# Statistics of the modulation input taken in the expert stage, and the first steps of the layer stage moved into its end

**Profile.** One profiled execution on the slowest core, in us unless ns is written; L12 is line 12 of the kernel. 1 busy time (PEld: TensorE's weight loads), 2 busy tenths in 40 slices (PEclk: granted clock), 3 DMA queues, 4 the chain that ended last, 5 costly groups with the idle time before them and its releaser, 6 DMA issues.

```text
span 1304.7 us, 25433 instructions
## 1 busy us (share of the span) xinstructions
PE 1182.5 (91%) x7753; PEld 977.5 (75%) x7753; DVE 1005.4 (77%) x2940; ACT 934.6 (72%) x2296; POOL 503.9 (39%) x669
## 2 busy tenths in 40 slices
PE   4999978999999999999488999999868998899997
PEld 2899867888888888888267778888756666778886
DVE  4788857777777778777689999999867887677675
ACT  1356426888888888898257789888848988566665
POOL 1455523232332323333544332222255651245555
PEclk7899979999999999999789999999988999999999
DMA  8000003212221122122100000000000000000000
GB/s 296 4 10 10 10 3 145 45 44 44 40 41 43 46 41 45 41 51 50 31 14 17 15 13 2 4 8 10 8 22 18 18 14 2 2 13 26 13 23 23
DMA packets 42614, 42.45 MB, mean 33 GB/s; under 512 B 4320, under 2 KB 41440, under 8 KB 42096
## 3 DMA queue, kind: packets, MB, share of 16 engines
q1 hardware_dynamic: 42480, 40.82, 11.9%
HBM read 38.48 MB, written 2.33 MB: 31 GB/s over the span
## 4 chain that ended last, share of the span: by engine, by line
PE 64%; DVE 13%; issue 11%; POOL 6%; ACT 5%; DMA 1%; POOLq 0%; DVEq 0%; ACTq 0%; SPq 0%
PE bank L261 13%; PE bank L262 12%; PE bank L263 12%; PE bank L1265 4%; PE bank L1644 4%; PE bank L1198 2%; POOL w_b L662 2%; DVE w_d L1782 2%; PE bank L1210 2%; PE bank L333 2%; PE bank L1221 2%; DVE st L288 1%; PE bank L1275 1%; DVE xn L325 1%; ACT w_a L1664 1%
## 5 line engine op out<-in xcount | busy, mean ns | idle before, releaser
L1052 DVE TENSOR_TENSOR lo_b<-w_ab,hi_b 128x512 fp32r<-128x512 f32 x256 | 212.3, 836 | 101.3 <-ACT hi_b L926 100.7
L925 ACT ACTIVATE w_ab<-bank,pb 128x512 f32<-128x512 f32 x256 | 176.7, 690 | 53.2 <-PE bank L263 39.4
L1088 POOL TENSOR_TENSOR summed_b<-summed_b,w_b 128x512 f32<-128x512 f32 x56 | 94.2, 1683 | 217.5 <-DVE w_b L1045 217.5
L926 ACT ACTIVATE hi_b<-bank,pb 128x512 fp32r<-128x512 f32 x256 | 175.1, 684 | 0.0
L309 POOL TENSOR_TENSOR ve<-mv,epsilons 128x2 f32<-128x2 f32 x128 | 28.9, 226 | 266.5 <-DVE mv L292 266.2
L1999 POOL TENSOR_TENSOR w_a<-w_a 128x512 f32<-128x512 f32 x64 | 83.2, 1299 | 84.9 <-ACT w_a L1738 84.4
L261 PE MATMUL bank<-xp_hi,w_hi 128*128 128x512 f32 x256 | 114.0, 445 | 0.0
L261 PE MATMUL bank<-hi_b,w_hi 128*128 128x512 f32 x256 | 100.9, 394 | 0.8 <-DVE lo_b L1052 0.8
L262 PE MATMUL bank<-lo_b,w_hi 128*128 128x512 f32 x256 | 101.2, 395 | 0.0
L263 PE MATMUL bank<-xp_hi,w_lo 128*128 128x512 f32 x256 | 101.0, 395 | 0.0
L262 PE MATMUL bank<-xp_lo,w_hi 128*128 128x512 f32 x256 | 101.0, 394 | 0.0
(11 more groups left out here) (278 smaller groups left out, 3505.3 us busy)
## 6 DMA issues: line engine op xcount, KB each, us to landing
G_b<-gates SPq DMA_DIRECT2D x128, 128.0 KB, 4.0
pw<-in_pw SPq DMA_DIRECT2D x1, 4096.0 KB, 14.0
gate<-modrow SPq DMA_DIRECT2D x64, 64.0 KB, 2.9
modb<-modrow SPq DMA_DIRECT2D x32, 128.0 KB, 2.9
X<-in_x SPq DMA_DIRECT2D x4, 512.0 KB, 10.7
out<-X SPq DMA_DIRECT2D x8, 256.0 KB, 2.8
pd<-in_pd SPq DMA_DIRECT2D x1, 1993.0 KB, 10.1
pa<-in_pa SPq DMA_DIRECT2D x1, 1921.5 KB, 10.3
```

The source lines that it names most:

```text
L925: nc.scalar.activation(r_b[:, g % 3, :], h_banks[g % 3][:, :], ACT.Relu, bias=bias)
L926: nc.scalar.activation(hi_b[:, c % 4, :], h_banks[g % 3][:, :], ACT.Relu, bias=bias)\
L1052: nc.vector.tensor_tensor(out=lo_b[:, c % 4, :], in0=r_b[:, (m * CHUNKS + c) % 3, :], in1=hi_b[:, c % 4, :].bitcast(fp32), op=ALU.subtract)\
L1088: nc.gpsimd.tensor_tensor(out=summed_b[m % 2], in0=src, in1=gated_b[:, e % 2, :], op=ALU.add).then_inc(SBP["s"], 1)
```

**Starting point.**

| what | value |
|---|---|
| median of 3 runs | 1312.46 us (1308.45 to 1313.45) |
| the profiled execution's own time | 1306.59 us |
| its span | 1304.7 us |
| PE, DVE, ACT, POOL busy | 91%, 77%, 72%, 39% |
| mean granted TensorE clock | 0.965 |
| 610 to 620 us, end of the expert stage | PE 10.00, DVE 6.71, ACT 9.10, POOL 3.49 us busy |
| 630 to 635 us | PE 0.00, DVE 1.97, ACT 0.00, POOL 2.70 us busy, granted clock 0.51 |
| 635 to 640 us | PE 0.66, DVE 4.36, ACT 0.40, POOL 4.61 us busy, granted clock 0.50 |
| 640 to 645 us | PE 4.06, DVE 3.36, ACT 2.15, POOL 3.11 us busy, granted clock 0.63 |

**Reference program.**

```python
    # block 0, second sublayer: the expert stage ("b")
    h = _layernorm(x) * (1 + cb) + sb
    x = x + gb * _L0_ffn_ref(h, ...)      # attention, then 8 dense experts
    # block 1, first sublayer: the layer stage ("c")
    h = _layernorm(x) * (1 + ca) + sa     # Z in the kernel
    x = x + ga * _L1_attn_ref(h, ...)     # 2 layers
    # block 1, second sublayer: stage "d"
    h = _layernorm(x) * (1 + cb) + sb
    x = x + gb * _L1_ffn_ref(h, ...)

def _L0_ffn_ref(x, ...):
    ...
    x = x + a
    gates = softmax(x @ Wg + bg)
    hmid = relu(einsum('bsh,ehd->bsed', x, W1) + b1)
    eout = einsum('bsed,edh->bseh', hmid, W2) + b2
    return x + einsum('bse,bseh->bsh', gates, eout)

def _layer(x, ...):                       # one of the 2 layers
    xl = _ln(x, ln1_g, ln1_b)
    q, k, v = xl @ wq + bq, xl @ wk + bk, xl @ wv + bv
    ...
    probs = softmax(einsum('bqhd,bkhd->bhqk', q, k))
    x = x + einsum('bhqk,bkhd->bqhd', probs, v) @ wo
    xl2 = _ln(x, ln2_g, ln2_b)
    hid = xl2 @ w1 + b1
    hid = hid * sigmoid(1.702 * hid)
    return x + hid @ w2
```

**Patch.** The statistics of `X` for the first 14 samples are taken in steps 5 to 18 of the expert stage and kept in the new tiles `mv_x` and `rs_x`; the last two samples' are taken in the layer stage. The steps -2 to 1 of the layer stage's VectorE and GpSimd work are issued at four slots inside steps 17 and 18 of the expert stage, with the loads of the first four modulation rows. GpSimd's modulation waits for the expert products that last read the part of w1 it writes over. TensorE and ScalarE start the layer stage at step 1, behind the last `yt` instead of the last addition to `X`; VectorE and GpSimd go on at step 2 without a common wait. The subtraction that gives the low half of the layers' w1 moves from VectorE (step 3) to GpSimd (steps 3 and 4).

```diff
@@ -80,9 +80,9 @@
-def pipeline_of_two_layers(lag, step, lead, next_from, next_step):
-
-    for i in range(-lead, 2 * B + lag):
+def pipeline_of_two_layers(lag, step, first, next_from, next_step):
+
+    for i in range(first, 2 * B + lag):
         step(Step(i, layers=2))
@@ -194,6 +194,8 @@
         bq_scaled = sb("bq_scaled", [128, 1])[:, :]
+        mv_x = sb("mv_x", [128, B, NT, 2])
+        rs_x = sb("rs_x", [128, B, NT])
         bvo = sb("bvo", [128, 1])[:, :]
@@ -704,6 +706,7 @@
         W2_BEHIND, GATED_BEHIND = 3, 4
+        C_STEPS = {(B + 1, 6): -2, (B + 1, 12): -1, (B + 2, 4): 0, (B + 2, 10): 1}
         h_banks = [banks[k] for k in (3, 4, 5)]
@@ -959,7 +962,7 @@
-        def dve_b(dve):
+        def dve_b(dve, c_step):
             def step(i):
@@ -968,6 +971,10 @@
                                                 op=ALU.subtract).then_inc(SB["xl"], 1)
+                    if (i, k) in C_STEPS:
+                        dve.wait_ge(in_c, 48)
+                        dve.wait_ge(prep_c, 4)
+                        c_step(Step(C_STEPS[i, k], layers=2))
                     for a in atts if k == 4 else ():
@@ -1007,6 +1014,8 @@
                         norm_apply(dve, LB, 0, n, n % 2, X)
+                    if k == 12 and 0 <= i - 5 < X_IN_B:
+                        stats_x(dve, LCX, i - 5)
                     for o in outs if k == 11 else ():
@@ -1071,10 +1080,14 @@
-        def pool_b(pool):
+        def pool_b(pool, c_step):
             def step(i):
...
                 for k in range(SLOTS_S):
+                    if (i, k) in C_STEPS:
+                        pool.wait_ge(in_c, 48)
+                        pool.wait_ge(prep_c, 4)
+                        c_step(Step(C_STEPS[i, k], layers=2))
                     m, c = chunk_at(i, k, GATED_BEHIND)
@@ -1091,6 +1104,8 @@
                         norm_rstd(pool, LB, 0, n, n % 2)
+                    if k == 13 and 0 <= i - 5 < X_IN_B:
+                        rstd_x(pool, LCX, i - 5)
                     if k == 9 and pair_done(i) is not None:
@@ -1132,14 +1147,50 @@
                 step(i)
-
+                if i == B:
+                    mod_rows_c(sp, 0)
+                    mod_rows_c(sp, 1)
+                if i == B + 2:
+                    mod_rows_c(sp, 2)
+                    mod_rows_c(sp, 3)
+
+        X_IN_B = B - 2
+
+        def stats_x(dve, L, b):
+
+            dve.wait_ge(SBP["x"], SBP.n("x", b // 2 + 1))
+            nc.vector.memset(tick[:, 4:5], 0.0)
+            for t in range(NT):
+                nc.vector.bn_stats(st[2][:, b % 2, t, :], X[:, b, t, :]).then_inc(L["st"], 1)
+            dve.wait_ge(L["st"], L.n("st", b * NT + NT))
+            nc.vector.memset(tick[:, 5:6], 0.0)
+            for t in range(NT):
+                nc.vector.bn_aggr(mv_x[:, b, t, :], st[2][:, b % 2, t, :]).then_inc(L["mv"], 1)
+
+        def rstd_x(pool, L, b):
+
+            pool.wait_ge(L["mv"], L.n("mv", b * NT + NT))
+            nc.gpsimd.tensor_tensor(out=ve[2][:, b % 2, :], in0=mv_x[:, b, :, 1], in1=epsilons[:, 0, :], op=ALU.add)\
+                .then_inc(L["ve"], 1)
+            pool.wait_ge(L["ve"], L.n("ve", b + 1))
+            nc.gpsimd.tensor_tensor(out=rs_x[:, b, :], in0=ve[2][:, b % 2, :], in1=nhalf[:, 0:NT], op=ALU.pow)\
+                .then_inc(L["rs"], 1)
+
+        def mod_rows_c(sp, b):
+            sp.wait_ge(SCZ["z"], SCZ.n("z", b - 1))
+            load_rows(sp, mod_row, modb, 1, 0, 2, b, b % 2)
...
             if s.live(-1):
-                norm_apply(dve, L, 2, s.b(-1), s.p(-1), X, used=(S, "za"))
-            if s.live(-2):
-                norm_stats(dve, L, 2, s.b(-2), s.p(-2), X)
+                b = s.b(-1)
+                dve.wait_ge(L["rs"], L.n("rs", b + 1))
+                dve.wait_ge(S["za"], S.n("za", b - 1))
+                for t in range(NT):
+                    nc.vector.tensor_scalar(xn[2][:, b % 2, t, :], X[:, b, t, :], mv_x[:, b, t, 0:1],
+                                            rs_x[:, b, t:t + 1], ALU.subtract, ALU.mult).then_inc(L["xn"], 1)
+            if s.live(-2) and s.b(-2) >= X_IN_B:
+                stats_x(dve, L, s.b(-2))
@@ -1148,6 +1199,7 @@
                 pool.wait_ge(mod_row[p], (s.half(-1) + rows) * 16 + 16)
+                pool.wait_ge(SBP["h"], SBP.n("h", (PAIRS - 1) * CHUNKS + CH * (b // 2 + 1)))
                 nc.gpsimd.tensor_tensor(out=zm[:, p, :, :], in0=xn[2][:, p, :, :],
@@ -1155,8 +1207,8 @@
                                         op=ALU.add).then_inc(S["z"], 1)
-            if s.live(-2):
-                norm_rstd(pool, L, 2, s.b(-2), s.p(-2))
+            if s.live(-2) and s.b(-2) >= X_IN_B:
+                rstd_x(pool, L, s.b(-2))
@@ -1187,6 +1239,9 @@
         def pe_c(pe, d_step):
+            def rest():
+                pipeline_of_two_layers(LAG_C, step, 1, D_FROM, d_step)
+
             def step(s):
@@ -1279,9 +1334,12 @@
                     norm_transpose(pe, L, 0, s.b(1), s.p(1), banks[0])
-            pipeline_of_two_layers(LAG_C, step, 2, D_FROM, d_step)
+            return step, rest
...
         def act_c(act, d_step):
+            def rest():
+                pipeline_of_two_layers(LAG_C, step, 1, D_FROM, d_step)
+
             def step(s):
@@ -1348,15 +1406,13 @@
                                          bias=col(PACK_C, pk, "b1")).then_inc(L["h"], 1)
-            pipeline_of_two_layers(LAG_C, step, 2, D_FROM, d_step)
+            return step, rest
...
         def dve_c(dve, d_step):
+            def rest():
+                pipeline_of_two_layers(LAG_C, step, 2, D_FROM, d_step)
+
             def step(s):
-                if s.i == 3:
-                    for l in range(2):
-                        dve.wait_ge(w1_hi_ready, l + 1)
-                        nc.vector.tensor_tensor(out=w1_lo_c[l], in0=col(PACK_C, pc[l], "w1"),
-                                                in1=w1_hi_c[l].bitcast(fp32), op=ALU.subtract).then_inc(w1_lo_ready, 1)
                 if s.live(3):
...
@@ -1446,7 +1502,15 @@
         def pool_c(pool, d_step):
+            def rest():
+                pipeline_of_two_layers(LAG_C, step, 2, D_FROM, d_step)
+
             def step(s):
+                if s.i in (3, 4):
+                    l = s.i - 3
+                    pool.wait_ge(w1_hi_ready, l + 1)
+                    nc.gpsimd.tensor_tensor(out=w1_lo_c[l], in0=col(PACK_C, pc[l], "w1"),
+                                            in1=w1_hi_c[l].bitcast(fp32), op=ALU.subtract).then_inc(w1_lo_ready, 1)
                 if s.live(4):
@@ -1455,17 +1519,14 @@
                     modulate_pool(pool, SCZ, LCX, first_layer(s), 0)
-            pipeline_of_two_layers(LAG_C, step, 2, D_FROM, d_step)
+            return step, rest
...
         def sp_c(sp):
-            def shift_and_scale(s):
-                sp.wait_ge(SCZ["z"], SCZ.n("z", s.b(0) - 1))
-                load_rows(sp, mod_row, modb, 1, 0, 2, s.b(0), s.p(0))
-
             def gates(s):
...
                 load_rows(sp, gate_row, gate, 1, 2, 1, s.b(0), s.p(0))
-            pipeline(sp, 0, shift_and_scale)
+            for b in range(4, B):
+                mod_rows_c(sp, b)
             for b in range(2):
@@ -2041,7 +2102,7 @@
         def before_c(eng):
-            eng.wait_ge(SBP["x"], SBP.n("x", PAIRS))
+            eng.wait_ge(SBP["y"], SBP.n("y", PAIRS))
             eng.wait_ge(in_c, 48)
@@ -2091,14 +2152,14 @@
             pool.wait_ge(half_ready, 3)
-            b_early, b_rest = pool_b(pool)
+            d_step, d_rest = pool_d(pool)
+            c_step, c_rest = pool_c(pool, d_step)
+            b_early, b_rest = pool_b(pool, c_step)
             pool_a(pool, b_early)
             b_rest()
-            before_c(pool)
             pool.wait_ge(in_d, 32)
             pool.wait_ge(prep_d, 2)
-            d_step, d_rest = pool_d(pool)
-            pool_c(pool, d_step)
+            c_rest()
             d_rest()
@@ -2107,14 +2168,15 @@
             act.wait_ge(modT_ready, 4)
+            d_step, d_rest = act_d(act)
+            c_step, c_rest = act_c(act, d_step)
             b_early, b_rest = act_b(act)
...
             act.wait_ge(prep_d, 2)
-            d_step, d_rest = act_d(act)
-            act_c(act, d_step)
+            c_rest()
             d_rest()
...
@@ -2154,14 +2217,14 @@
             dve.wait_ge(in_x0, 16)
-            b_early, b_rest = dve_b(dve)
+            d_step, d_rest = dve_d(dve)
+            c_step, c_rest = dve_c(dve, d_step)
+            b_early, b_rest = dve_b(dve, c_step)
             dve_a(dve, b_early)
             b_rest()
-            before_c(dve)
             dve.wait_ge(in_d, 32)
             dve.wait_ge(prep_d, 2)
-            d_step, d_rest = dve_d(dve)
-            dve_c(dve, d_step)
+            c_rest()
             d_rest()
```

More of the change, by code:

```diff
@@ L2132, in _ @@
             ins.then_inc(mrow_mm, 1)
+            d_step, d_rest = pe_d(pe)
+            c_step, c_rest = pe_c(pe, d_step)
             b_early, b_rest = pe_b(pe)
@@ L2138, in _ @@
             pe.wait_ge(prep_d, 2)
```

(3 more changed lines are left out.)

**Effect.** Faster: a run takes 1.1% less time than it did.

| what | before | after |
|---|---|---|
| median | 1312.95 us (1308.45 to 1315.55, 4 runs) | 1297.85 us (1296.43 to 1299.73, 4 runs) |
| after / before | | 0.9888, 95% interval 0.9863 to 0.9914 |
| the profiled execution's own time | 1306.59 us | 1298.81 us |

The kernel became 1.1% faster, 15.1 us by the medians; by the interval 11.3 to 18 us. The profiled executions differ by 7.8 us only, since that of before was faster than all its unprofiled runs.

The account below looks back on a forecast made before the run. The expert stage was taken as bound by TensorE, followed by a serial start-up; 9.6 + 2.3 + 4 - 2 = 13.9 us less gave 1298.5 us, 8 in 10 between 1291 and 1305.5; faster by over 0.5% 0.87.

Parts of the forecast that it names:

- The early start: Between last `yt` and the layer stage's first transpose: work done inside the expert stage lets TensorE transpose right away, 9.6 us saved.
- The low halves of w1: Before the layer stage's first row maxima: the subtraction holding VectorE costs the chain nothing on GpSimd, 2.3 us saved.
- The lighter first layer: First layer, 660 to 780 us: without VectorE's statistics of X, a third of some 12 us idle returns, 4 us.
- The charge for VectorE's extra work in the expert stage: Expert stage: 0.8 us in 14 steps and bursts in the last two, mostly hidden by slack, 2 us added.
- The rival named for the other side: VectorE's additions delay TensorE, first layer returns nothing, start-up shortened half: 1314 us; within 0.5% 0.10, slower 0.03.

**Why the prediction was right, and where it was right by luck.**

The forecast was 1298.5 us, faster by over 0.5%; measured were 1297.85 us and a ratio of 0.9888 (0.9863 to 0.9914). The total came out, but of its four terms only that for the first layer held, and a part of the gain as large as the biggest measured one was in no term.

The main cause is double: the moved and removed work between the last expert product and the end of the first layer, and the new place of tiles in SBUF, which the change did not intend. Moving the tiles alone, with not one instruction changed, took the old kernel from 1311.19 to 1304.47 us (ratio 0.9946, 0.9915 to 0.9978). The changed instructions with every old tile left in its place took it to 1302.63 us (ratio 0.9933, 0.9902 to 0.9964). The product of the two ratios is 0.988, within the 0.9863 to 0.9914 measured for the change. So about 6.7 us (3 to 11 by the interval) come from where tiles of the expert stage lie, and about 8.6 us (5 to 13) from all the rest of the change: in the traces 11 to 12 us up to the first layer's end, less 3 to 4 us lost in the expert stage. The timed runs do not say which is the larger. The traces put 5 to 6 us on the tiles.

Point by point:

- **The early start, forecast at 9.6 us: 4.9 us.** The forecast took the whole time from the end of the last `yt` (the last expert result times its gate row) to the layer stage's first transpose as saved. The reading of the chain was right: statistics, powers, modulation and row loads stood there, and with the change the transpose follows 0.06 us behind `yt`. The step that failed is that `yt` was taken to stay where it was. VectorE's queue was examined for harm, GpSimd's was not. GpSimd does the last expert sums in order behind the early steps, and one of these waits for modulation row 2, whose load stands behind the last gate loads in SyncE's queue; GpSimd idled 6.0 us, and `yt` came 7.5 instead of 2.9 us behind the last product. With only that load issued one expert step sooner, the first transpose stood 4.0 us behind the last product instead of 8.2, against 13.1 before the change: 9.2 us, nearly the size forecast. The Trainium skill, "DMA: Bandwidth & Descriptors", section "Anatomy of one DMA — SWDGE (gpsimd) path", says that DMA engines do not wait on semaphores and that any such wait happens on the issuing sequencer before dispatch. The trace agrees: SyncE issued nothing from 615.3 to 620.15 us, then the last gates until 620.94 us, and row 2's load right behind them at 620.99 us.
- **The low halves of w1, forecast at 2.3 us: 0.6 us where it was looked for.** The forecast booked to this subtraction the whole time that it held VectorE in front of the first row maximum. The way from transpose to first row maximum did shrink by 2.1 us (9.0 to 6.9), but with the subtraction alone put back on VectorE it was 7.5. The 2.3 us were read from the old kernel's queue. In the changed kernel the same pair takes 1.29 instead of 2.35 us on VectorE and starts 6.3 instead of 6.8 us behind the transpose, so that it hides for the most part behind the scores. The statistics of X that stood in front of it are gone; why it runs faster was not tried.
- **The lighter first layer, forecast at 4 us: 3 to 5 us.** With the statistics of X put back into the layer stage alone, the kernel took 1303.19 us, 3.9 us more than the changed kernel beside it. The stretch from the first transpose to the sixteenth sample's second residual grew from 186.4 to 188.4 us in six traces to 191.5 us, 2.4 us of that in the steady steps. VectorE is busy 37 of 40 us there, and putting its 0.8 us per step back lengthened a step from 9.6 to 10.1 us, so it takes part in setting the step, as was read. Together with the first two terms the first layer's end comes 11 to 12 us sooner behind the last expert product (195.8 and 194.6 against 206.9 us).
- **The charge for VectorE's extra work in the expert stage, 2 us: 0.3 us, and a loss of 3 to 4 us that this work did not make.** The extra work hid in the slack, as argued: with the tiles in the same place, the middle pairs of samples take 52.97 us with and without it, and the way from the sixth `yt` to the last product 79.9 against 79.6 us. But the changed kernels take 3.0 to 3.4 us longer from the stage's first product to its first `yt`. All seven traces of changed kernels show a clock at half for 6.8 us there, beginning between 222 and 227 us (mean share 0.85 and 93 or 94 matmuls in the 26 us from the stage's first product on), and none of the three traces of unchanged instructions does (0.99, with 106 to 109). A share of 0.5 is the lower of TensorE's levels, 1.2 instead of 2.4 GHz. In both kinds TensorE waits twice for VectorE around that time, 1.4 to 1.6 us and then 0.7 to 1.4 us; where the clock falls, it falls during the second wait. The length of these waits does not separate the two kinds. The first operation that the change adds comes at 283 to 288 us, later than this, and the fall is there as well with no early steps, and with all statistics of X out of the expert stage until 573 us. So neither of them is its cause; what lets the clock fall stays open.
- **What was not in the sum: the tiles' place, 5 to 6 us in the traces and 6.7 us timed.** Nothing on the page points to it, because TensorE is at 100% of the stretch either way. It is seen in counts, 497 matmuls in 106 us before and 501 with the tiles moved, and faintly in the busy time of the weight loads, 87.1 to 87.2 us against 87.9.

The rival named for the other side, VectorE's additions passed on to TensorE product by product, did not happen. Its sum was wrong besides: 14 x 0.8 us and 4 us of bursts, against half of the start-up's 9.6 + 2.3 us, add up to about 1322 us, not 1314. The forecast's closeness is luck in good part, errors that cancel: 4.7 us too much for the start and 1 to 2 us too little for the expert stage's cost stand against 5 to 6 us of placement that no term held. The 2.3 us of the low halves came in nearly whole over their stretch, but only 0.6 us of it from their move.

**What to carry to other kernels.**

When steps of the next stage are moved under the end of a running one, go through every queue that the moved work enters, the load queue too, and ask for each wait in it what stands behind it: the gain at the start was halved by one load issued one step late. A time read off the old kernel's queue is not what an operation costs once the work around it is moved too: 2.3 us there were 0.6 us in the new one. When a tile is added in front of others, compare against the old kernel with the same tile allocated but unused, before any of the gain is credited to the change; and for an engine that the profile shows as full, compare counts of instructions in equal stretches, not busy shares. Before a loss is charged to added work, look whether that work has run by then: nearly all of the loss here stood some 50 us ahead of the first added operation.

**What the runs showed of the hardware.**

- The pace of back-to-back fp32 products on TensorE differed with the place of tiles in SBUF. At a granted clock of 1.00 the product after a 128x512 one that reads `lo_b` starts 0.234 us behind it with the old places and 0.226 us with the operands moved by 384 bytes; after one that reads `xp_hi` against the low half of w1, 0.233 and 0.230 us; after one that reads `hi_b` against the high half, 0.231 us with both. Over a pair of samples this makes 53.57 us (three traces) and 52.97 us (seven). The Trainium skill, "SBUF — State Buffer", section "Operand start alignment", asks that an operand start at a multiple of its element size and calls that a matter of legality, not of speed; both places meet it, and the traces show that two legal places differ in speed, by 1.1% of a pair's time. Which property of the address does it, which of the moved tiles, and whether it is TensorE's reads or the other engines' traffic, was not tried.
- VectorE's subtraction of 128x512 (two SBUF inputs) took 1.21 us in the kernel before and 0.68 us put back on VectorE in the changed one, on the same tiles. In the first case GpSimd's 128x256 operations on SBUF ran beside it, and one of them took 1.05 us against 0.73 us just before. In the second GpSimd ran a 128x2 addition beside it, which took 1.51 us against 0.20 us in the kernel before. Which of the two engines gives way, and when, was not tried.
- A load of a 128 KB modulation row landed after 2.9 us in the median. At the expert stage's end two of them issued back to back right behind gate loads took 5.1 and 5.0 us; in the kernel with one load sooner, where they are issued one at a time, they took 4.4 and 3.9 us.
